# An attention and mixture-of-experts block: own terms subtracted, expert rows and slots at other places in the batch

**Profile.** The page is one execution under the profiler, slowest core; times in us unless marked ns, Lnnn a source line. Parts: engine busy times, 40 slices in busy tenths (PEclk is TensorE's granted clock), DMA queues, the critical chain, the costliest instruction groups (busy, mean ns, idle before and its releaser), DMA issues.

```text
span 698.1 us, 13562 instructions
## 1 busy us (share of the span) xinstructions
PE 626.9 (90%) x4332; PEld 570.1 (82%) x4332; DVE 485.4 (70%) x1467; ACT 406.9 (58%) x663; POOL 406.1 (58%) x382
## 2 busy tenths in 40 slices
PE   2787999889898888988998699999999999999995
PEld 2466888878787777877897589999999999999995
DVE  5949889697888969696996257454545545453498
ACT  4674977858585767464534256556655655665441
POOL 5879443667677776678667036556555555565100
PEclk9998999999999999999999799999999999999998
DMA  8000000101010001011124635665666565620692
GB/s 309 1 1 1 0 1 1 34 18 40 19 40 24 32 23 32 31 36 39 32 93 164 198 106 172 213 180 184 195 200 196 178 215 180 192 87 24 258 367 113
DMA packets 29436, 73.79 MB, mean 106 GB/s; under 512 B 7078, under 2 KB 11310, under 8 KB 29392
## 3 DMA queue, kind: packets, MB, share of 16 engines
q1 hardware_dynamic: 20032, 55.85, 24.9%
q0 software_dynamic: 8640, 16.93, 6.8%
q10 hardware_dynamic: 720, 0.47, 0.2%
HBM read 50.91 MB, written 23.22 MB: 106 GB/s over the span
## 4 chain that ended last, share of the span: by engine, by line
PE 43%; DVE 35%; ACT 7%; issue 6%; POOL 5%; DMA 3%; POOLq 0%; SPq 0%; ACTq 0%; DVEq 0%
PE value L1533 13%; DVE work L948 6%; PE misc L1533 6%; PE score L1397 6%; PE score L1399 6%; PE score L1398 6%; POOL rows_x L552 5%; DVE stats L859 3%; PE value L1425 2%; DVE rows_all L969 2%; PE value L1580 2%; ACT work L679 2%; ACT work L681 2%; ACT w_ring L659 2%; DVE rows_all L938 2%
## 5 line engine op out<-in xcount | busy, mean ns | idle before, releaser
L619 POOL DMA_INDIRECT rows_z<-tile_y,tags x142 | 142.8, 1006 | 121.2 <-DVE tile_y L1259 47.9
L1425 PEld LDWEIGHTS value<-w_ring,work 128*128 128x128 f32 x768 | 94.0, 195 | 10.9 <-DVE work L954 7.9
L1425 PE MATMUL value<-w_ring,work 128*128 128x129 f32 x768 | 96.1, 279 | 5.6 <-DVE work L954 5.5
L1397 PE MATMUL score<-h_hi,h_lo 128*128 128x512 f32 (+1 forms) x252 | 94.3, 374 | 4.4 <-DVE h_hi L1049 4.3
L948 DVE TENSOR_TENSOR work<-score,lw 128x1024 f32<-128x1024 f32 x64 | 77.9, 1217 | 27.2 <-PE score L1399 26.9
L679 ACT ACTIVATE work<-work 128x1024 f32<-128x1024 f32 x64 | 67.2, 1050 | 46.1 <-DVE work L948 46.1
L1399 PE MATMUL score<-h_hi,h_lo 128*128 128x512 f32 (+1 forms) x252 | 89.2, 354 | 0.0
L1398 PE MATMUL score<-h_hi,h_lo 128*128 128x512 f32 (+1 forms) x252 | 88.9, 353 | 0.0
L766 ACT ACTIVATE work<-score,w_ring 128x512 f32<-128x512 f32 (+1 forms) x96 | 53.0, 615 | 60.7 <-PE score L1399 59.1
L552 POOL DMA_INDIRECT rows_x<-work,slot x64 | 66.9, 1045 | 35.0 <-issue 17.7
L681 ACT ACTIVATE work<-work 128x1024 f32<-128x1024 f32 x64 | 67.8, 1059 | 2.0
(11 more groups left out here) (246 smaller groups left out, 1372.1 us busy)
## 6 DMA issues: line engine op xcount, KB each, us to landing
w_ring<-packs SPq DMA_DIRECT2D x24, 578.0 KB, 3.7
rows_all<-packs SPq DMA_DIRECT2D x23, 578.0 KB, 3.9
lw<-rows_x SPq DMA_DIRECT2D x24, 260.0 KB, 3.5
res<-x SPq DMA_DIRECT2D x8, 512.0 KB, 8.4
h_t<-rows_z SPq DMA_DIRECT2D x4, 1024.0 KB, 8.4
rows_z<-tile_y,tags POOLq DMA_INDIRECT x142
rows_all<-rows_z SPq DMA_DIRECT2D x2, 1024.0 KB, 13.6
out<-res SPq DMA_DIRECT2D x8, 256.0 KB, 3.3
```

The source lines that it names most:

```text
L619: nc.gpsimd.indirect_dma_start(rows_z[:, :], bass.IndirectOffsetOnAxis(ap=tags[pos][:, k, 0:1].bitcast(I32), axis=0), tile_y[par][:, k, :] ...
L1397: nc.tensor.matmul(out, a_lo, b_hi, start=True, stop=False)
L1425: ins = nc.tensor.matmul(value[:, s // 3, c0:c0 + D + 1], prob[:, t % 4, s * P:(s + 1) * P], normal[b % 3][:, t, :], start=(t == 0 and s % ...
```

**Starting point.**

| quantity | value |
|---|---|
| median of 3 runs | 701.48 us (701.46 to 704.2) |
| profiled execution | 699.87 us, span 698.1 us |
| busy PE / PEld | 626.9 / 570.1 us |
| busy DVE / ACT / POOL | 485.4 / 406.9 / 406.1 us |
| rounds 3 to 6, start to start | 36.7, 36.8, 37.7, 37.7 us |
| last scatter issued, experts' phase | near 384 us, 388 to 698 us |

**Task.**

```python
h = _layernorm(x) * (1 + ca) + sa
w = exp(tanh((h @ W + b) @ h.T * lw))        # lw = 1/(|i-j| + 1e-7), 0 for i == j
w = w * (1 - eye)                            # a token does not attend to itself
x = x + ga * ((w / (sum(w) + 1e-7)) @ h)
h = _layernorm(x) * (1 + cb) + sb
logits = h @ Wg                              # two best of 8 experts, softmax of the two
out = x + gb * (two weighted experts(h) + shared_expert(h))
```

**Change tried.** Nothing clears the diagonal any more. The value sums contain each token's own row (weight 1) and its own 1 in the divisor; VectorE subtracts the normalised tokens with their column of ones from the sums when it takes them out of PSUM, and the scaling by the divisor follows later in the round. GpSimd makes the expert rows of batch b-1 at the end of round b, where it made them at the start of round b+1, and writes both steps into the rows themselves; the shift addition moves from the start of a round to its end, ahead of rstd. In the last round VectorE makes those rows. The slots are assigned before the tokens are added (they were assigned behind the fifth weighing), and the scatters of a batch are shared out differently over two rounds: 6 and 10 where it was 10 and 6.

```diff
 # GpSimd
             def expert_rows(b):
                 pool.wait_ge(ln2_xhat, b + 1)
-                pool.wait_ge(h2t_ps_ready, 2 * b + 2)
...
-                nc.gpsimd.tensor_tensor(xhat2[:, :, :], xhat2[:, :, :], scale, ALU.mult).then_inc(ln2_mod_step, 1)
+                to = rows_1[b % 2][:, :, 0:D]
+                nc.gpsimd.tensor_tensor(to, xhat2[:, :, :], scale, ALU.mult).then_inc(ln2_mod_step, 1)
                 pool.wait_ge(ln2_mod_step, b + 1)
-                nc.gpsimd.tensor_tensor(rows_1[b % 2][:, :, 0:D], xhat2[:, :, :], shift_, ALU.add).then_inc(ln2_h, 1)
+                nc.gpsimd.tensor_tensor(to, to, shift_, ALU.add).then_inc(ln2_h, 1)
...
-            LATE = 3
+            SOON = 3
             def batch(b, par):
-                if exists(b - 2):
-                    expert_rows(b - 2)
...
-                if exists(b + 1):
-                    add_shift(b + 1)
                 if exists(b - 3):
-                    for i in range(LATE):
-                        scatter_step(b - 3, 2 * (G - LATE + i), G * b + 1 + i)
-                if exists(b - 1):
-                    rstd_2(b - 1)
...
+                    for i in range(SOON, G):
+                        if 2 * i == G:
+                            pool.wait_ge(second_rows, b - 2)
+                        scatter_step(b - 3, 2 * i, G * b + (i - SOON) * 3 // (G - SOON))
                 if exists(b - 2):
-                    wait_alone(pool, (slots_ready, b - 1))
-                    for i in range(G - LATE):
-                        if 2 * i == G:
-                            wait_alone(pool, (second_rows, b - 1))
-                        scatter_step(b - 2, 2 * i, G * b + LATE + i)
+                    pool.wait_ge(slots_ready, b - 1)
+                    for i in range(SOON if b < B - 1 else 2):
+                        scatter_step(b - 2, 2 * i, G * b + 3 + i)
+                if 0 < b < B - 1:
+                    add_shift(b + 1)
+                    rstd_2(b - 1)
+                    if b == 1:
+                        rstd_1(AHEAD, B)
+                    expert_rows(b - 1)
+                if b == B - 1:
+                    rstd_2(b - 1)
+                    for i in range(2, G // 2):
+                        scatter_step(b - 2, 2 * i, G * b + 3 + i)
 # VectorE
-            def clear_diagonal(b, t):
-                dve.wait_ge(exp_done, G * b + t + 1)
-                own = prob[:, t % 4, t * P:(t + 1) * P]
-                nc.vector.tensor_tensor(own, own, offdiag[:, :], ALU.mult).then_inc(prob_ready, 1)
             def attend(b):
                 dve.wait_ge(value_step, G * b + G)
...
+                    sums_of = value[:, i, 0:n * (D + 1)].rearrange("p (s d) -> p s d", d=D + 1)
+                    ins = nc.vector.tensor_tensor(others[:, 3 * i:3 * i + n, :], sums_of, normal[b % 3][:, 3 * i:3 * i + n, :], ALU.subtract)
+                ins.then_inc(value_used, 1)
+            def scale_attended(b):
...
+                    ins = nc.vector.scalar_tensor_tensor(out=others[:, g, 0:D], in0=others[:, g, 0:D], scalar=rden[:, g:g + 1], in1=mod[:, b, 1, :],
+                                                         op0=ALU.mult, op1=ALU.mult)
...
             def batch(b, par):      # all clear_diagonal calls are gone
...
                     attend(b - 1)
                 weigh(b, 2)
+                    scale_attended(b - 1)
                     split_h(b + 1, 1 - par, 0)
                 weigh(b, 3)
                     split_h(b + 1, 1 - par, 1)
-                    add_attended(b - 1)
-                    moments_2(b - 1)
+                    assign(b - 2)
                     split_q(b + 1, 1 - par, 0)
                 weigh(b, 4)
-                    assign(b - 2)
+                    add_attended(b - 1)
+                    moments_2(b - 1)
                     split_q(b + 1, 1 - par, 1)
+                if b == B - 1:
+                    normalise_2(b - 1)
                 weigh(b, 5)
+                if 0 < b < B - 1:
                     normalise_2(b - 1)
+                if b == B - 1:
+                    rows_before_last()        # the expert rows of the last batch but one, on VectorE
                 weigh(b, 6)
                 weigh(b, 7)
...
             count_chosen(B - 2, route_chain[B - 2])
             attend(B - 1)
+            split_x(1, 1, shared_rows(1))
+            take_ranks(B - 2)
+            assign(B - 2)
+            scale_attended(B - 1)
             add_attended(B - 1)
             moments_2(B - 1)
-            take_ranks(B - 2)
-            assign(B - 2)
 # TensorE: values(b, t) waits for exp_done; in the last round the transposes and gate
 # logits of the batch before come up to two key tiles earlier, and ranks(B - 2) stands
 # ahead of shared_up(1)
```

More of the change, by code:

```diff
@@ L126, in adaln_moe @@
         ident = sb("ident", [P, P])
-        offdiag = sb("offdiag", [P, P])
         before = sb("before", [P, P])
@@ L161, in adaln_moe @@
         NORMAL, ROWS = G * (D + 1), G * ROW
-        rows_all = sb("rows_all", [P, NORMAL + S + ROWS + S])
+        rows_all = sb("rows_all", [P, NORMAL + S + ROWS + NORMAL])
         last_xhat = rows_all[:, 0:S].rearrange("p (g d) -> p g d", g=G)
@@ L165, in adaln_moe @@
         row_2 = rows_all[:, NORMAL + S:NORMAL + S + ROWS].rearrange("p (g r) -> p g r", g=G)
-        attended = rows_all[:, NORMAL + S + ROWS:NORMAL + S + ROWS + S].rearrange("p (g d) -> p g d", g=G)
+        others = rows_all[:, NORMAL + S + ROWS:NORMAL + S + ROWS + NORMAL].rearrange("p (g d) -> p g d", g=G)
         w_exp = [w_ring[:, i * PACK:(i + 1) * PACK] for i in range(RING)]
@@ L246, in adaln_moe @@
         xt_ps = value[:, 2, :]
-        def value_at(s):
-            return value[:, s // 3, (s % 3) * (D + 1):(s % 3) * (D + 1) + D]
         cond_loaded = sem("cond_loaded")
@@ L277, in adaln_moe @@
         shift_added = sem("shift_added")
+        att_scaled = sem("att_scaled")
         att_added = sem("att_added")
@@ L291, in adaln_moe @@
         exp_done = sem("exp_done")
-        prob_ready = sem("prob_ready")
         value_step = sem("value_step")
@@ L473, in _ @@
             step(nc.gpsimd.memset(ident[:, :], 0.0), wait=False)
-            step(nc.gpsimd.memset(offdiag[:, :], 1.0), wait=False)
             step(nc.gpsimd.memset(before[:, :], 1.0), wait=False)
@@ L477, in _ @@
             step(nc.gpsimd.affine_select(out=ident[:, :], in_=ident[:, :], compare_op=ALU.not_equal, fill=1.0,
-                                         base=0, pattern=[[-1, P]], channel_multiplier=1), wait=False)
-            step(nc.gpsimd.affine_select(out=offdiag[:, :], in_=offdiag[:, :], compare_op=ALU.not_equal, fill=0.0,
                                          base=0, pattern=[[-1, P]], channel_multiplier=1), wait=False)
@@ L531, in rstd_2 @@
             def rstd_2(b):
-                wait_alone(pool, (ln2_moments, b + 1))
+                pool.wait_ge(ln2_moments, b + 1)
                 nc.gpsimd.tensor_scalar(rstd2[:, :], moments2[:, :, 1], EPS_LN, None, ALU.add).then_inc(ln2_pool_step, 1)
@@ L558, in scatter_step @@
                 scatter(b, m)
-                if b % 2:
-                    pool.wait_ge(prob_ready, at)
                 scatter(b, m + 1)
-            LATE = 3
+            SOON = 3
             def batch(b, par):
-                if exists(b - 2):
-                    expert_rows(b - 2)
                 if b == 0:
@@ L571, in batch @@
                     rstd_1(3, AHEAD)
-                if exists(b + 1):
+                    add_shift(1)
+                if exists(b - 3):
+                    for i in range(SOON, G):
+                        if 2 * i == G:
+                            pool.wait_ge(second_rows, b - 2)
+                        scatter_step(b - 3, 2 * i, G * b + (i - SOON) * 3 // (G - SOON))
+                if exists(b - 2):
+                    pool.wait_ge(slots_ready, b - 1)
+                    for i in range(SOON if b < B - 1 else 2):
+                        scatter_step(b - 2, 2 * i, G * b + 3 + i)
+                if 0 < b < B - 1:
                     add_shift(b + 1)
-                if exists(b - 3):
-                    for i in range(LATE):
-                        scatter_step(b - 3, 2 * (G - LATE + i), G * b + 1 + i)
-                if exists(b - 1):
                     rstd_2(b - 1)
-                if b == 1:
-                    rstd_1(AHEAD, B)
-                if exists(b - 2):
-                    wait_alone(pool, (slots_ready, b - 1))
-                    for i in range(G - LATE):
-                        if 2 * i == G:
-                            wait_alone(pool, (second_rows, b - 1))
-                        scatter_step(b - 2, 2 * i, G * b + LATE + i)
+                    if b == 1:
[5 more added lines that the diff above has]
+                        scatter_step(b - 2, 2 * i, G * b + 3 + i)
             rstd_1(1, 2)
@@ L592, in _ @@
             batches(pool, batch)
[L593 to L596, removed]
+            pool.wait_ge(second_rows, B - 2)
```

(103 more changed lines are left out.)

**Effect.** New time over old: 1.060, so slower.

The changed kernel takes 744.45 us (740.34 to 746.01) beside 701.54 us for the kernel before: 1.060 times as long, 95% interval 1.0575 to 1.0623. The profiled execution has a span of 739.8 us, 41.7 us more than before.

What follows compares the result with a forecast made beforehand. The prediction took VectorE to set the pace through most of a batch, TensorE with ScalarE at its end. From 701.5 us it added 13 and took off 5, giving 709 us, range 688 to 720.

Steps and rivals of the forecast that it cites:

- the late rstd: GpSimd's second layer norm rstd comes behind two scatters and the shift addition; VectorE's normalisation starts some 7 us after weighing six.
- 701.5 + 13 - 5 us: Whole kernel: 701.5 us before, 13 us added, 5 us taken off (3 at the end, 2 in the first two batches).
- the 13 us for the rounds: Added time in the sum for five middle batches, each forecast 2 to 4 us longer, 10 to 18 us over the five.
- the 3 us of gain at the end: Kernel's end: shared-weight splits no longer meet GpSimd's row arithmetic and slots come before the moments, 3 us saved.
- its rows ready at 31 us into the round: Middle batches: normalised rows ready at 31 us instead of 25.7.
- the sixth weighing near 22 us: Middle batches on VectorE: weighing six ends near 22 us instead of 23.4.
- The three subtractions: VectorE's subtractions from PSUM, replacing the clears, cost about 1.2 us a batch.
- 10 us pass from the normalised rows to the next round: Middle batches: from normalised rows to the next batch takes 10 us instead of 12.
- the forecast period, 41 us: Middle batches: upper end of a forecast period of 40 to 41 us, 2 to 4 us longer than before.
- the count of 31 + 10 us: Middle batch period: normalised rows at 31 us, then 10 us to the next batch.
- the first two rounds would gain 2 us: First two batches: 2 us saved, part of the 5 us taken off in the sum.
- moving the expert rows frees VectorE at a round's start: Batch start: VectorE no longer stands still for GpSimd in one-hot and cast, about 4 us a batch regained.

**Why the prediction was right in direction and wrong in size.**

The main cause: in rounds 2 to 6 GpSimd made the second layer norm's rstd behind two scatters that wait for the sixth weighing and behind the shift addition. It started at 177.74 us in round 3, 6.6 us after its moments were done (171.1 us), and VectorE stood 6.9 us for it. The changed kernel takes 744.45 us; with rstd alone moved ahead of those three instructions it takes 702.47 us. The kernel before with only the addition and rstd made late takes 749.16 us in a single execution, beside its 701.3 us; six scatters stand ahead of rstd there. The second cause is the last round, 8.9 us longer: TensorE's transposes were put ahead of the third value sums and stood 9.5 us for the same normalisation. With the last round's order put back on three engines together the kernel takes 737.16 us, with both moves 696.89 us.

The prediction saw the late rstd, and priced it right as a wait. Two terms of its sum, 701.5 + 13 - 5 us, failed: the 13 us for the rounds measured 32.6, and the 3 us of gain at the end measured a loss of 8.9.

- That the normalisation would start some 7 us behind the sixth weighing, with its rows ready at 31 us into the round: right. The idle time was 6.87 us, and the seventh weighing, which comes behind the normalisation, started at 31.1 us (181.84 less 150.71).
- That VectorE would reach the sixth weighing near 22 us and be through with it: right, it ended at 22.2 us (21.0 us and its 1.21). The three subtractions cost 1.36 us where 1.2 were given.
- That 10 us pass from the normalised rows to the next round: this term failed. It was 12.9 us in round 3 (181.84 to 194.72) and 11.4 to 12.9 in the five rounds, because the stretch was priced with TensorE at full clock. TensorE stood 8.1 us first and came back at half clock: in round 3 transposes 1.09 and 1.06 us for 0.63 and 0.60, value sums 3.65 for 1.95, the first two score products 0.78 and 0.49 for 0.48 and 0.40. When the standing time was cut to 1.66 us by the early rstd, the clock stayed at 1.00, the value sums took 1.95 us again, and the same stretch took 10.1 us in each of the five rounds, as the prediction had it. The difference is 1.3 to 2.8 us a round and 11.5 us in all.
- That the rounds would grow by 10 to 18 us in all, 13 in the sum: they grew by 32.6. The upper end of the forecast period, 41 us, gives 21.4 us over the five rounds (205 less 183.6), and the rest of the measured 43.2 us on average gives the other 11.1, the slow stretch of the point above. Taking 13 us for the sum, and not the 21 us that the count of 31 + 10 us gave, was a step down without a row for it.
- That the end would gain 3 us: wrong in sign, by a loss of 8.9 us. The prediction looked at the splits of the shared weights (they did fall, the first from 3.37 to 0.69 us) and at the slots. From the last weighing to the last round's mark, the first scatter of the last batch but one, the kernel did gain, but 1.5 us (23.3 to 21.8). The prediction left out the changed place of TensorE's transposes: the scores and values that stand behind them in TensorE's list had to wait with them, and the last weighing came some 10 us later in the round (36.2 us into it, where it was 25.9).
- That the first two rounds would gain 2 us: they lost 0.5 us.
- That moving the expert rows frees VectorE at a round's start, by about 4 us a round: the rows fell as forecast, the round by less. The one-hot fell from 2.31 to 0.22 us and the cast from 1.4 to 0.18. With both late waits taken away rounds 3 to 6 take 34.8 us where the kernel before had 36.8 to 37.7, 2 to 3 us less, and the whole takes 0.9946 times its time (0.9920 to 0.9973). Some 1.0 us of that lies ahead of the seventh weighing, which starts 24.7 us into the round and not 25.7, and 1.0 to 2.0 us behind it (10.1 for 11.1 to 12.0). TensorE's granted clock is 1.00 through such a round and was 0.95 before. How much the freed VectorE and the clock each gave was not separated, nor how the 6.9 us divide between the wait for the sixth weighing, the scatters and the addition, other than by their rows (1.26 us for each scatter from the weighing on, 2.34 for the addition).

With rstd early alone the kernel does not beat the one before, though its rounds 2 to 6 are 9.9 us shorter in all. The last round keeps its 8.9 us, and round 2 starts 3.1 us later. Some 2.0 us of that is the shift addition, which then runs beside the normalisation of round 1: that took 4.15 us there, and 2.14 us in the changed kernel, where the addition comes earlier.

**What to carry to other kernels.**

On an engine that serves its list in order, what another engine waits for belongs ahead of work that is only paced: 4.9 us of scatters and addition, and the paced wait in front of them, ahead of a 1.9 us rstd cost 42 us over the kernel. When a wait falls on TensorE, look at the granted clock of the matmuls behind it, and add what a lower one costs to the wait itself: here 1.3 to 2.8 us on top of some 8. Before a paced queue is lengthened or reordered, look in each round, the last one too, for the one short instruction in it that the critical engine needs.

**What the runs showed of the hardware.**

TensorE's clock came back late even from a short wait: in the kernel with both moves it stood 4.5 us ahead of the last round's transposes, and the stretch behind has this row (window, its length, busy time of the five engines with instruction counts, TensorE's granted clock, DMA share, GB/s):

```profile
308.40:312.00 3.60, 3.54 (x18) 3.57 (x19) 3.54 (x3) 0.78 (x1) 0.33 (x1) 0.53 0.06 19
```

Behind 1.66 us of idle time, in the rounds of the kernel with the early rstd, the row says 1.00. In round 5 of the kernel before, TensorE stood 1.97 us ahead of 234.30 us, and the granted clock from 234 to 238 us was 0.62.

Some of VectorE's instructions on SBUF alone are held up while GpSimd computes on a whole-batch tile. With the shift addition beside it the normalisation, eight instructions of 128 x 128, took about twice as long, as these rows of GpSimd and VectorE in round 1 of the kernel with the early rstd show:

```profile
95.17 2.35 POOL L522 TENSOR_TENSOR res<-res,mod 128x1024 f32<-128x1024 f32 x1
```
```profile
95.24 4.15 DVE L937 TENSOR_SCALAR rows_all<-res,moments,rstd 128x128 f32<-128x128 f32 x8 [0.35 <-POOL rstd L528]
```

The extra 2.0 us is nearly the addition's length. The search for the two best experts, on SBUF as well, is not held up: its FIND_INDEX8 take 0.16 us each from 214.22 to 215.33 us in the kernel before, with GpSimd on the expert rows, and 0.16 us from 149.61 us on in the changed kernel, where GpSimd stands. The weighings, which read PSUM and SBUF, are not touched: 1.21 us at 181.84 us in the changed kernel, with GpSimd on the expert rows from 182.00 us on, as elsewhere. The Trainium skill, "GPSIMD Engine Reference", section "8. Key points", says that GpSimd shares its SBUF interfaces with VectorE and contends with instructions that have two SBUF inputs or run in a two-port mode; the rows agree with it for the one-hot, which has two SBUF inputs.
